# Delta recurrence: kk with kq, and w1T with w1, issued call by call in turn

### Which function is being tuned?

```python
def step(S, inp):
    q_t, k_t, v_t, g_t, b_t = inp
    S = S * jnp.exp(g_t)[..., None, None]
    delta = (v_t - jnp.einsum('bhk,bhkv->bhv', k_t, S)) * b_t[..., None]
    S = S + k_t[..., None] * delta[:, :, None, :]
    return (S, jnp.einsum('bhk,bhkv->bhv', q_t, S))
```

### What does the change do?

In the list, `w1` of a side moves up to stand directly behind its `w1T`, and `kq` directly behind its `kk`. On TensorE the two steps of each couple become one, whose calls alternate: one of the first product, one of the second, for each head and sequence. The waits of both stand ahead of it, and both products are signalled as full behind its last two calls. The operands, the banks and the number of matmuls stay.

```diff
@@ -1983,32 +1983,30 @@
                 do("P", n, 1, i)
                 if i == 0:
                     do("w1T", end, 0)
+                    do("w1", end, 0)
                     do("prepare", begin, 1)
                 if i == 1:
-                    do("w1", end, 1)
                     do("tk1", begin, 0)
                 if i == 2:
                     do("delta", end, 1)
                     do("tq1", begin, 0)
                 if i == 3:
                     do("kk", begin, 0)
+                    do("kq", begin, 0)
                 if i == 4:
                     do("kk", begin, 1)
+                    do("kq", begin, 1)
                 do("XY", n, 0, i)
-                if i == 0:
-                    do("w1", end, 0)
                 if i == 1:
                     do("state", end, 0)
                 if i == 2:
                     do("state", end, 1)
                 if i == 3:
-                    do("kq", begin, 0)
                     do("tk1", begin, 1)
-                if i == 4:
-                    do("kq", begin, 1)
                 do("XY", n, 1, i)
                 if i == 0:
                     do("w1T", end, 1)
+                    do("w1", end, 1)
                     do("tk0", begin, 0)
                 if i == 1:
                     do("out", end, 0)
@@ -2222,6 +2220,16 @@
                                                     stop=True)
                     is_full(last, name, n, s, i)
 
+                def two_products(names, n, s, lhsT, rhs, out_rows):
+
+                    o = [bank(name, n, s) for name in names]
+                    for h in range(DH):
+                        for b in range(B):
+                            last = [nc.tensor.matmul(head(o[a], h, out_rows[a][b]), lhsT[a](h, b), rhs[a](h, b),
+                                                     start=True, stop=True) for a in range(2)]
+                    for a in range(2):
+                        is_full(last[a], names[a], n, s)
+
                 def head_T(t, m, h, b):
 
                     at_ = (h % 3) * P + b * J
@@ -2231,13 +2239,10 @@
                     wait_used(pe, "tk1", n, s)
                     wait_used(pe, "tq1", n, s)
                     wait_free(pe, "kk", n, s)
-                    product("kk", n, s, lambda h, b: head_T(ksT[s], 1, h, b),
-                            lambda h, b: head_T(qsT[s][:, n % 2], 1, h, b))
-
-                def kq(n, s):
                     wait_free(pe, "kq", n, s)
-                    product("kq", n, s, lambda h, b: head_T(ksT[s], 0, h, b),
-                            lambda h, b: head_T(qsT[s][:, n % 2], 0, h, b))
+                    two_products(("kk", "kq"), n, s,
+                                 [lambda h, b, m=m: head_T(ksT[s], m, h, b) for m in (1, 0)],
+                                 [lambda h, b, m=m: head_T(qsT[s][:, n % 2], m, h, b) for m in (1, 0)], (rows, rows))
 
                 def x0(n, s):
                     pe.wait_ge(y_done[s], n + 1)
@@ -2267,13 +2272,12 @@
                     wait_used(pe, "Y", n, s, NL - 1)
                     pe.wait_ge(rest_done[s], n + 1)
                     wait_free(pe, "w1T", n, s)
-                    product("w1T", n, s, lambda h, b: wr[s][rows[b], n % 2, h, DV:],
-                            lambda h, b: head(yy[s][:, n % 2], h, rows[b]), krows)
-
-                def w1_(n, s):
                     wait_free(pe, "w1", n, s)
-                    product("w1", n, s, lambda h, b: head(yy[s][:, n % 2], h, rows[b]),
-                            lambda h, b: wr[s][rows[b], n % 2, h, 0:DV])
+                    two_products(("w1T", "w1"), n, s,
+                                 (lambda h, b: wr[s][rows[b], n % 2, h, DV:],
+                                  lambda h, b: head(yy[s][:, n % 2], h, rows[b])),
+                                 (lambda h, b: head(yy[s][:, n % 2], h, rows[b]),
+                                  lambda h, b: wr[s][rows[b], n % 2, h, 0:DV]), (krows, rows))
 
                 def delta(n, s):
                     wait_used(pe, "w1T", n, s)
@@ -2308,8 +2312,8 @@
 
                 turns({"tk0": transpose("tk0", ks, 0, 2 * DK), "tk1": transpose("tk1", ks, 1, 2 * DK),
                        "tq0": transpose("tq0", qs, 0, P), "tq1": transpose("tq1", qs, 1, P),
-                       "decay": decay, "kk": kk, "kq": kq, "x0": x0, "P": level_p, "XY": level_xy, "w1T": w1T,
-                       "w1": w1_, "delta": delta, "state": state_, "out": out})
+                       "decay": decay, "kk": kk, "x0": x0, "P": level_p, "XY": level_xy, "w1T": w1T,
+                       "delta": delta, "state": state_, "out": out})
 
             @block.scalar
             def _(act):
```

### What does the profiler show before the change?

One profiled execution on the slowest core, in us unless ns is written; L12 is line 12 of the kernel. 1 busy time (PEld: TensorE's weight loads), 2 busy tenths in 40 slices (PEclk: granted clock), 3 DMA queues, 4 the chain that ended last, 5 costly groups with the idle time before them and its releaser, 6 DMA issues. The chain is left out here.

```text
span 1258.0 us, 24563 instructions
## 1 busy us (share of the span) xinstructions
PE 1056.0 (84%) x9576; PEld 827.7 (66%) x9576; DVE 605.2 (48%) x1274; ACT 482.2 (38%) x992; POOL 450.5 (36%) x516
## 2 busy tenths in 40 slices
PE   3999999999998998599999624586599999588996
PEld 1776776767766875499999601343488889455574
DVE  5233332333322337577777446757243434457544
ACT  3344434444343024377777402244223232133221
POOL 2233223332232121566767077100555661131500
PEclk8999999999999998799999865797699999798899
DMA  4100000000002010478777253000000000620671
GB/s 175 38 26 13 13 25 13 25 13 13 25 1 87 25 34 0 110 212 235 223 217 231 71 183 92 16 1 1 1 3 4 3 3 4 170 89 6 208 233 48
DMA packets 51183, 90.81 MB, mean 72 GB/s; under 512 B 8673, under 2 KB 29730, under 8 KB 50722
## 3 DMA queue, kind: packets, MB, share of 16 engines
q1 hardware_dynamic: 28704, 52.73, 13.2%
q0 software_dynamic: 7680, 21.24, 7.1%
q10 hardware_dynamic: 14722, 15.74, 3.5%
HBM read 73.68 MB, written 16.01 MB: 71 GB/s over the span
## 5 line engine op out<-in xcount | busy, mean ns | idle before, releaser
L579 POOL TENSOR_TENSOR pr<-pr,inv 128x128 f32<-128x128 f32 (+3 forms) x128 | 88.1, 719 | 228.3 <-DVE inv L538 228.3
L1207 POOL DMA_INDIRECT xe<-h_rows,ids x90 | 105.1, 1167 | 41.9 <-POOL ids L1203 23.6
L532 DVE TENSOR_REDUCE nmax<-ps 128x1 f32<-128x512 f32 (+3 forms) x128 | 57.0, 487 | 113.3 <-PE ps L451 113.3
L626 ACT ACTIVATE pr<-ps,nmax 128x512 f32<-128x512 f32 (+3 forms) x128 | 66.4, 526 | 82.2 <-DVE nmax L532 82.0
L483 PE MATMUL ps<-pt,h 128*128 128x512 f32 (+3 forms) x256 | 75.5, 438 | 11.5 <-DVE pt L545 10.4
L448 PE MATMUL ps<-kT,qT 128*128 128x512 f32 (+3 forms) x256 | 84.9, 454 | 0.0
L483 PEld LDWEIGHTS ps<-pt,h 128*128 128x128 f32 x256 | 47.2, 189 | 41.8 <-issue 29.6
L269 POOL TENSOR_TENSOR h<-h,mod 128x256 f32<-128x256 f32 x32 | 25.8, 825 | 135.8 <-DVE h L262 135.8
L355 PE MATMUL ps<-xT_s,wgu_s 128*128 128x384 f32 (+1 forms) x192 | 67.6, 352 | 1.2 <-issue 1.2
L356 PE MATMUL ps<-xT_s,wgu_s 128*128 128x384 f32 (+1 forms) x192 | 65.0, 338 | 0.0
L357 PE MATMUL ps<-xT_s,wgu_s 128*128 128x384 f32 (+1 forms) x192 | 64.8, 337 | 0.0
(11 more groups left out here) (309 smaller groups left out, 2641.8 us busy)
## 6 DMA issues: line engine op xcount, KB each, us to landing
y_rows<-ye ACTq DMA_DIRECT2D x32, 384.0 KB, 5.9
wgu<-in_w_gu SPq DMA_DIRECT2D x32, 368.0 KB, 4.7
wgu<-in_w_gu SPq DMA_DIRECT2D x32, 352.0 KB
w<-in_w_qkv SPq DMA_DIRECT2D x16, 384.0 KB, 3.0
wd<-in_w_down SPq DMA_DIRECT2D x32, 176.0 KB
wd<-in_w_down SPq DMA_DIRECT2D x32, 128.0 KB, 5.0
wm<-in_wmod ACTq DMA_DIRECT2D x6, 512.0 KB, 8.7
h_rows<-h SPq DMA_DIRECT2D x2, 1024.0 KB, 4.5
```

Source lines behind the costliest of these rows:

```text
L532: last = nc.vector.tensor_reduce(nmax[:, b, q:q + 1], k.ps[:, S0 + n, col:col + (q + 1) * P], axis=X, op=ALU.max, negate=True)
L579: last = nc.gpsimd.tensor_tensor(s, s, inv[:, b, q:q + 1].broadcast_to([P, (q + 1) * P]), ALU.mult)
L626: last = nc.scalar.activation(pr[:, b, at[q][0]:at[q][1]], k.ps[:, S0 + n, col:col + (q + 1) * P], ACT.Exp, bias=nmax[:, b, q:q + 1], accu ...
L1207: nc.gpsimd.indirect_dma_start(out=xe[:, slot, s], out_offset=None, in_=h_dram, in_offset=bass.IndirectOffsetOnAxis(ap=ids[:, slot, s:s + ...
```

### How long did it take before?

| | |
|---|---|
| time, median of 3 runs (range) | 1260.11 us (1260.04 to 1262.46) |
| the profiled execution | 1259.76 us, span 1258.0 us |
| TensorE busy over the span | 1056.0 us (84%) |
| VectorE, ScalarE, GpSimd busy | 605.2, 482.2, 450.5 us |
| stretch 886 to 1070 us (recurrence), TensorE busy | 170.38 of 184.00 us, clock 0.95 |

### What was expected?

The prediction took TensorE to bound the recurrence. From 1260.1 us it added 22 us for mixing the shapes of w1T and w1 and took off 4 us for kk with kq: 1278 us, between 1252 and 1290.

### Did it help?

Change in run time: +5.1%.

The kernel takes 1323.57 us (median of 4 runs, 1321.07 to 1326.66) against 1260.07 us for the kernel before in the same comparison: ratio 1.0506, 95% interval 1.0474 to 1.0538. It is 63.5 us slower. The trace puts this in the recurrence: from its first transpose to the last record of its last `out` it took 190.65 us before (886.17 to 1076.82 us) and 253.46 us after (888.42 to 1141.88 us), 62.8 us more, with the same 4544 matmul records and the same work on the other engines.

What follows compares the result with a forecast made beforehand.

Steps and rivals of the forecast that it cites:

- Step 1: In the recurrence: TensorE is the limit, busy 20.00 of 20.00 us, so work added or removed there goes straight into the time.
- Step 2: In w1T and w1 mixed: 23 shape changes at 0.10 us, with lost overlap about 2.8 us, eight times: 22 us.
- Step 3: In the recurrence: TensorE taken at full clock, as in the profile before; no term for a fall, no size.
- Step 4: In kk and kq alternated: one entry and exit saved, 2 us, plus part of up to 5.6 us streaming; 4 us off.
- The other side: In w1T and w1: 0.10 us is overlapping corners' conflict; pairs save 0.3 to 0.7 us, about 1253 us; faster: 0.27.

### Why was the prediction wrong?

The direction was right, the size was not. The prediction said 1278 us, between 1252 and 1290, and 1323.57 us was measured. Two steps failed: the price of mixing the two shapes was too small, and the fall of TensorE's clock had no term at all.

**The main cause.** w1T uses corners of TensorE of 64 by 32 partitions, w1 corners of 64 by 64. Alternating them call by call makes 23 passages from one shape to the other in each of 8 chunks. At each passage no record starts for 0.15 us, where a full stream starts one every 0.03 us on average. While such couples ran, TensorE's clock also fell to its lower level. A couple of w1T and w1 took 1.54 to 1.64 us when issued one product after the other and 6.25 to 9.27 us when alternated, of which 5.8 us is the estimate for full clock (twelve times 0.48 us). With the alternation of these two alone taken away, list and key products kept, the kernel took 1257.38 us instead of 1323.57. With the alternation kept and one shape given to both (w1 cut into calls of 32 output partitions) it took 1258.78 us. The Trainium skill, page "TensorEngine Tiling (Array Packing)", section "Tiling Modes", says that a change of the tiling mode drains the engine while a change of the tile does not; both runs agree with it. That the array is empty in these 0.15 us is not seen in the trace, where the ends of matmuls are modelled.

**Step 1, TensorE bounds the recurrence, so its time is the kernel's.** Right. TensorE had 20.00 of 20.00 us busy before, and the recurrence grew by 62.8 us where the kernel grew by 63.5.

**Step 2, mixing the shapes costs at each passage.** The mechanism was right; the term was too small. The forecast took 0.10 us a passage, from one product taking 0.79 us instead of 0.70 where a change of shape followed it, and added 0.5 us for lost overlap: 2.8 us a chunk, 22 us in all. At full clock it was 5.8 - 1.54 = 4.3 us a chunk, 34 us in all, or 0.19 us for each of the 22 passages more. The row gave only what is lost ahead of one passage out of a full stream of 24 records. The prediction had a fuller price in its own rows: kk, with a passage on either side of it, took 0.84 us where X and Y in a stream took 0.70, and a block inside the couple also has a passage on either side, so 0.14 us each. The doses show the rest: with 5 passages instead of 1 the couple took 2.07 instead of 1.54 us, 0.13 us for each; with 11 passages 2.87 us, again 0.13 us; with 23 it jumped to 5.8 us. Up to 11 each block still holds records on two corners that overlap, 0.03 us apart. With 23 each block is one call, two records on one corner, 0.08 to 0.11 us apart, and a block of two records takes as long (0.22 and 0.26 us) as one of four (0.24 and 0.26 us). So the overlap within a product was lost as well. At 0.13 us the 22 passages are 2.9 us, where the forecast had 2.3; the other 1.4 us I put down to that overlap, where it had 0.5.

**Step 3, left out of the sum: TensorE's clock.** The forecast priced every record at the full 2.4 GHz and took the clock of 1.00 as given. In the trace after, the clock fell to 1.2 GHz seven times from 917 us on (the recurrence runs from 888 to 1142 us), each time while alternating calls ran, and the products behind them ran at it too: P took 1.48 us instead of 0.84 to 0.85. Over the recurrence the granted clock was 0.80, and 0.95 with the two products back to back. In the traces of these two kernels the recurrence differs by 66.9 us (253.46 and 186.55). The couples take 57.3 instead of 12.7 us, 44.6 us more; 34 us of that is the estimate of what eight couples lose at full clock, which leaves about 11 us for the low clock inside them. The other 22.3 us lie outside the couples, in the same products in the same order. With the two traces laid side by side record by record, 21.0 us of it are in steps that ran at a granted clock of 0.50 in the one and 1.00 in the other. About 32 of the 66.9 us is thus the clock, nearly as much as the 34 us of the mixing at full clock. The Trainium skill, page "TensorE: Matmul & The Clock Gate", section "What's actually happening", says that the default state is throttled and activity releases the throttle. In line with it the clock stayed at 1.00 in the middle pairs with 5 or 11 passages and fell there only with 23. No run set the clock apart from the passages: the only kernel that lost it in the middle pairs also had the most of them. What brings it down so early is therefore not shown further than that.

**Step 4, kk and kq in turn gain.** Right, and more than forecast. With that part alone the kernel took 1255.08 us against 1260.64 us (ratio 0.9962, 0.9940 to 0.9984). The forecast gave it 4 us, about half of the 7.6 us that it would be if four corners streamed at once. In the trace nearly all of it came: 48 records in 0.86 us, where 24 took 0.84, so 0.82 us a couple and 6.6 us for eight. Waits at the start, among them that of kk for kq's bank, give part of it back, and the recurrence became 4.4 us shorter. The gain is real and hidden under the loss.

**The other side.** The forecast's strongest rival was that the 0.10 us is a conflict of overlapping corners and not of shapes, and it took w1T and w1 to stand on four disjoint corners, for a time of about 1253 us. They do not: for sequence 1 the corner of w1T (output partitions 96 to 127) lies inside that of w1 (64 to 127), while for sequence 0 the two share only their rows. The trace after speaks against the conflict: at full clock the step from a w1T call to its w1 call takes 0.225 us for either sequence, with the corners overlapping or apart. Of the steps from a w1 call to the next w1T call every other one goes to a corner that shares neither rows nor columns with the last, and all of them take 0.255 us.

### What carries over to other kernels?

Small matmuls on different corners of TensorE overlapped here when issued in turn, as long as all of them used the same shape of corner (32x64, or 64x32); mixed call by call, 64x32 with 64x64, they did not. So sort calls by shape, and put products of one shape together across products and banks. Price a passage between shapes from a stream as thin as the new one will be; read off the edge of a full stream it comes out too cheap. Where the change thins TensorE's stream, add the clock as a term of its own: work behind the thinned stretch can cost almost twice (P took 1.48 us instead of 0.84).

### What did the runs show of the hardware?

Two products of 32x64 corners, alternating over four corners, start a record every 0.018 us on average (48 in 0.86 us), where two corners gave one every 0.03 us. With 64x32 corners 72 records took 1.48 us, 0.021 us each. The Trainium skill, page "TensorE: Matmul & The Clock Gate", section "Wait — 56ns, not 53.3ns?", states that start to start never drops below about 25 ns. These two readings lie under it, and here the measurement decides.

The two records of one call alone on a corner start 0.08 us apart for 32 output partitions and 0.11 us for 64. The trace shows the weight loads of the two standing apart in the same way. The full timeline of the kernel after, weight loads (PEld) beside matmuls:

```profile
1006.44 0.13 PEld L2228 LDWEIGHTS ps<-yy,wr 64*32 64x32 f32 x2
1006.45 0.30 PE L2228 MATMUL ps<-yy,wr 64*32 64x64 f32 x2
...
1006.67 0.19 PEld L2228 LDWEIGHTS ps<-wr,yy 64*64 64x64 f32 x2
1006.67 0.33 PE L2228 MATMUL ps<-wr,yy 64*64 64x64 f32 x2
```

One load lasts 0.106 us for w1T and 0.133 us for w1 by the medians of the trace, so the second begins about 0.02 and 0.06 us behind the first, and its matmul 0.08 and 0.11 us behind the first matmul (0.30 and 0.33 us less the 0.216 and 0.218 us of one at full clock). The pair with the wider weight tile is the slower one; that the weight load is what sets its distance is read from the two standing apart together, and no run changed it alone.
